# Node bins of 96 in groups of 768 edges, with the one-hot and its transposes a group ahead, in the message stage of a graph layer

**Profiler page.** One profiled execution on the slowest core, in us unless ns is written; L12 is line 12 of the kernel. 1 busy time (PEld: TensorE's weight loads), 2 busy tenths in 40 slices (PEclk: granted clock), 3 DMA queues, 4 the chain that ended last, 5 costly groups with the idle time before them and its releaser, 6 DMA issues. The chain is left out here.

```text
span 1853.5 us, 41718 instructions
## 1 busy us (share of the span) xinstructions
PE 1446.5 (78%) x8932; PEld 1083.6 (58%) x8932; DVE 1161.7 (63%) x4078; ACT 930.5 (50%) x2267; POOL 843.2 (45%) x849
## 2 busy tenths in 40 slices
PE   6888525058888888888888599889999999997893
PEld 2222113047667666677676377677777777776892
DVE  6777675447766676767775256666666666666451
ACT  6999900025555555555554245555656656555000
POOL 1001100456666666666661376566666666660000
PEclk9999995569999999999998689999999999999897
DMA  4555590157878887788886298889889989986999
GB/s 130 189 174 177 174 47 9 49 146 228 240 228 233 232 240 223 231 234 233 235 236 161 62 198 211 196 212 211 206 214 212 214 208 207 213 202 155 287 356 262
DMA packets 544771, 364.95 MB, mean 197 GB/s; under 512 B 404767, under 2 KB 505891, under 8 KB 544712
## 3 DMA queue, kind: packets, MB, share of 16 engines
q1 hardware_dynamic: 402678, 243.48, 50.3%
q0 software_dynamic: 28592, 58.30, 13.2%
q10 hardware_dynamic: 113442, 62.54, 12.6%
HBM read 203.90 MB, written 160.21 MB: 196 GB/s over the span
## 5 line engine op out<-in xcount | busy, mean ns | idle before, releaser
L1421 POOL DMA_INDIRECT gotmp<-h_tab,idxmp x400 | 412.8, 1032 | 332.6 <-DMA edge_rows<-gotmp 119.0
L1779 POOL DMA_INDIRECT gotmq<-pqy_tab,shared x395 | 404.9, 1025 | 274.8 <-DMA edge_rows<-gotmq 121.0
L1552 PE MATMUL ps_omp<-w_cat,htmp 97*128 97x288 f32 x784 | 223.6, 430 | 70.3 <-ACT htmp L1605 70.3
L1533 PE MATMUL ps_aggmp<-ermp,hotmp 96*128 96x97 f32 x1568 | 193.5, 278 | 67.2 <-DVE hotmp L1460 67.2
L1533 PEld LDWEIGHTS ps_aggmp<-ermp,hotmp 96*128 96x128 f32 x1568 | 195.9, 196 | 78.1 <-issue 67.4
L1552 PEld LDWEIGHTS ps_omp<-w_cat,htmp 97*128 97x128 f32 x784 | 144.9, 195 | 128.4 <-ACT htmp L1605 51.9
L1929 PE MATMUL ps_qmq<-qmq,hot_tmq 128*128 128x128 f32 x1264 | 183.7, 289 | 42.0 <-ACT hot_tmq L1991 39.1
L1929 PEld LDWEIGHTS ps_qmq<-qmq,hot_tmq 128*128 128x128 f32 x1264 | 153.6, 192 | 103.6 <-ACT hot_tmq L1991 90.7
L376 PE MATMUL ps_e<-x,w_e 4*96 4x500 f32 x200 | 177.6, 1057 | 39.2 <-DMA x<-in_ea_t 38.2
L1611 ACT ACTIVATE mommp<-mommp,eps 128x4 f32<-128x4 f32 x98 | 29.1, 297 | 332.5 <-DVE mommp L1494 328.1
L1845 DVE TENSOR_TENSOR accmq<-accmq,sqmq 128x384 f32<-128x384 f32 x158 | 88.0, 557 | 123.2 <-ACT sqmq L2003 120.5
(11 more groups left out here) (192 smaller groups left out, 2407.2 us busy)
## 6 DMA issues: line engine op xcount, KB each, us to landing
pqy_tab<-pqymp SPq DMA_DIRECT2D x98, 576.0 KB, 3.3
ermq<-edge_rows SPq DMA_DIRECT2D x632, 49.0 KB
ermp<-edge_rows SPq DMA_DIRECT2D x392, 73.5 KB
st_tab<-s_tmq ACTq DMA_DIRECT2D x79, 280.0 KB
s_tfin<-st_tab SPq DMA_DIRECT2D x79, 280.0 KB, 5.5
edge_rows<-gotmp SPq DMA_DIRECT2D x100, 196.0 KB
edge_rows<-gotmq ACTq DMA_DIRECT2D x79, 245.0 KB
qmq<-pqy_tab SPq DMA_DIRECT2D x79, 240.0 KB
```

Of the source, the lines that this page charges most:

```text
L1421: pool.indirect_dma_start(got[:, u, k, 0:C], None, v.h1_tab[:, :], bass.IndirectOffsetOnAxis(ap=idx[:, u, 0, k:k + 1], axis=0)).then_inc(g ...
L1533: m = pe.matmul(ps_agg[:, u * 512 + w * A1:u * 512 + (w + 1) * A1], hot[:, u, w * SLOTS + r, :], er[:, u, w, r * ROW:r * ROW + A1], start= ...
L1552: m = pe.matmul(ps_o[:, w * 512:w * 512 + 3 * C], ht[:, u, w * P:(w + 1) * P], v.w_cat[:, :], start=True, stop=True)
L1779: pool.indirect_dma_start(got[:, j % R, k, 0:C], None, p_rows[:, :], bass.IndirectOffsetOnAxis(ap=v.src3[:, c:c + 1], axis=0)).then_inc(ga ...
```

**Timings so far.**

| what | value |
|---|---|
| median time of 3 runs | 1857.43 us (1851.14 to 1868.14) |
| the profiled execution's own time | 1855.04 us |
| its span, first to last instruction | 1853.5 us |
| TensorE matmul busy | 1446.5 us (78%) |
| VectorE busy | 1161.7 us (63%) |
| ScalarE busy | 930.5 us (50%) |
| GpSimd busy | 843.2 us (45%) |
| packets moved by DMA | 544771, 364.95 MB |

**Computes.**

```python
h = relu(layernorm(x))
x = x + mean over incoming edges of h[src]          # to nodes dst
h = relu(layernorm(x))
node = batchnorm(relu(h @ W_node + b_node))
edge = batchnorm(relu(edge_attr @ W_edge + b_edge))
msg  = batchnorm(relu(concat(h[src], h[dst], edge) @ W_msg + b_msg))
x = x + segment_sum(msg, dst) + node
```

**Change tried.** Groups grow from 640 to 768 edges and nodes, so that there are 66 of them; bins grow from 80 to 96 nodes, still 8 to a group with windows of 128 edge rows. The sixth block of edge products goes into the unused end of a bank of `ps_q`, and VectorE adds it with an instruction of its own. The tile `y` has one buffer where it had two, with its load put behind the load of the rows, and `sq` moves into other memory. On all three engines the transposes of the one-hot for the next group are made within the step of the present one; VectorE makes the next group's one-hot at the start and in the middle of its step. In the finish, a group's output takes two banks, with three groups in flight in place of six. The plan's division by 80 becomes one by 96.

```diff
-GE = 5 * P
+GE = 6 * P
-BIN = 80
-BINS = N // BIN
+BIN = 96
+BINS = -(-N // BIN)
...
 def message_phase(nc, v):
-    assert GROUPS == STEPS * U + 1
+    assert GROUPS == STEPS * U
-    HW = BW * NB1 + A1 - NB1
+    HW = BW * NB1
+    FIRST = 5
+    EXTRA = HALF * C + WIDE - C
-        y = sb("y", [P, 2, WP2, C])
-        sq, acc = sb("sq", [P, HALF, C]), sb("acc", [P, HALF, C])
+        y = sb("y", [P, WP2, C])
+        sq, acc = v.squares, sb("acc", [P, HALF, C])
...
 (SyncE)
-                def load_q_y(i, u):
+                def load_q(i, u):
                     g = number(i, u)
                     sp_wait(q_mm, 2 * (g - 1))
                     sp.dma_start(q[0:BIN, u % 2, 0:BW * C]...
-                    sp_wait(y_done, g - 1)
+                def load_y(i, u):
+                    g = number(i, u)
+                    sp_wait(y_done, g)
...
                 def step(i):
-                    for u in groups(i):
+                    for u in range(U):
                         if exists(*at(i, u, 1)):
-                            load_q_y(*at(i, u, 1))
+                            load_q(*at(i, u, 1))
                         if exists(*at(i, u, LEAD2 - 1)):
                             edge_loads(*at(i, u, LEAD2))
                         if exists(*at(i, u, 2)):
                             load_rows(*at(i, u, 2))
+                        if exists(*at(i, u, 1)):
+                            load_y(*at(i, u, 1))
...
 (VectorE, finish_rows)
-                    rows = got[:, u % R, :, 0:C]
-                    dve.tensor_tensor(rows, rows, ps_f[:, 0:WP2 * C].rearrange("p (k c) -> p k c", k=WP2), ALU.add).then_inc(rows_ready, 1)
+                    rows, rest = got[:, u % R, 0:FIRST, 0:C], got[:, u % R, FIRST:WP2, 0:C]
+                    dve.tensor_tensor(rows, rows, ps_f[:, 0:FIRST * C].rearrange("p (k c) -> p k c", k=FIRST), ALU.add)
+                    dve.tensor_tensor(rest, rest, ps_q[:, EXTRA:EXTRA + (WP2 - FIRST) * C].rearrange("p (k c) -> p k c", c=C), ALU.add
+                                      ).then_inc(rows_ready, 1)
...
 (VectorE, step)
-                        if exists(*at(i, u, LEAD2 - 1)):
-                            finish_rows(*at(i, u, LEAD2 - 1))
-                        scale_y(i, u)
-                        add_q(i, u, 0)
-                        if not is_first(i, u):
-                            accumulate(*at(i, u, -1), 1)
-                        add_y(i, u)
                         if exists(*at(i, u, 1)):
                             relative(*at(i, u, 1))
                             one_hot(*at(i, u, 1), 0)
-                        add_q(i, u, 1)
-                        accumulate(i, u, 0)
+                        add_q(i, u, 0)
+                        if exists(*at(i, u, LEAD2 - 1)):
+                            finish_rows(*at(i, u, LEAD2 - 1))
                         if exists(*at(i, u, 1)):
                             one_hot(*at(i, u, 1), 1)
+                        if not is_first(i, u):
+                            accumulate(*at(i, u, -1), 1)
+                        add_q(i, u, 1)
+                        scale_y(i, u)
+                        add_y(i, u)
+                        accumulate(i, u, 0)
...
 (TensorE, edge_products, then step)
-                        m = pe.matmul(ps_f[:, k * C:k * C + WIDE], ef[:, k * P:(k + 1) * P], v.w_ef[:, :], start=True, stop=True)
+                        if k < FIRST:
+                            m = pe.matmul(ps_f[:, k * C:k * C + WIDE], ef[:, k * P:(k + 1) * P], v.w_ef[:, :], start=True, stop=True)
+                        else:
+                            c = EXTRA + (k - FIRST) * C
+                            m = pe.matmul(ps_q[:, c:c + C], ef[:, k * P:(k + 1) * P], v.w_ef[:, 0:C], start=True, stop=True)
...
-                        turn_hot(i, u, 0)
+                        expand_q(i, u, 0)
                         if not is_first(i, u):
                             aggregate(*at(i, u, -1), 1)
-                        expand_q(i, u, 0)
-                        turn_hot(i, u, 1)
+                        if exists(*at(i, u, 1)):
+                            turn_hot(*at(i, u, 1), 0)
                         if more:
                             edge_features(*more, 0)
                         expand_q(i, u, 1)
+                        if exists(*at(i, u, 1)):
+                            turn_hot(*at(i, u, 1), 1)
                         aggregate(i, u, 0)
                         if more:
                             edge_features(*more, 1)
                             edge_products(*more)
...
 (ScalarE, step)
-                        take_hot(i, u, 0)
+                        message(i, u, 0)
                         if last:
                             take_sums(*last, 1)
                             store_sums(*last)
                             square(*last, 1)
+                        if exists(*at(i, u, 1)):
+                            take_hot(*at(i, u, 1), 0)
                         if exists(*at(i, u, LEAD2 - 1)):
                             store_edges(*at(i, u, LEAD2 - 1))
-                        take_hot(i, u, 1)
-                        message(i, u, 0)
                         if more:
                             edge_relu(*more, 0)
+                        message(i, u, 1)
+                        if exists(*at(i, u, 1)):
+                            take_hot(*at(i, u, 1), 1)
                         if more:
                             edge_relu(*more, 1)
-                        message(i, u, 1)
                         square(i, u, 0)
                         take_sums(i, u, 0)
...
 def finish_phase(nc, v):
-    BANKS = 6
+    BANKS = 3
+    PER = WP2 // 2
-        ps_o = st.enter_context(nc.psum_tensor("ps_ofin", [P, BANKS * 512], F32))
+        ps_o = st.enter_context(nc.psum_tensor("ps_ofin", [P, BANKS * 2 * 512], F32))
...
```

More of the change, by code:

```diff
@@ L111, in program @@
         rows4 = keep("rows4", [P, 4 * C])
-        shared = keep("shared", [P, NODE_GROUPS * 3 * W])
-        kept = shared[:, :].rearrange("p (g k) -> p g k", k=3 * W)
+        shared = keep("shared", [P, 2 * EDGE_GROUPS * T + HALF * C])
+        kept = shared[:, 0:NODE_GROUPS * 3 * W].rearrange("p (g k) -> p g k", k=3 * W)
         tiles = EDGE_GROUPS * T
         src3, dst_f = shared[:, 0:tiles].bitcast(I32), shared[:, tiles:2 * tiles]
+        squares = shared[:, 2 * tiles:2 * tiles + HALF * C].rearrange("p (w c) -> p w c", c=C)
         grams = keep("grams", [C, 2, A1])
@@ L128, in program @@
         v.ea_n = ea_t
-        v.s_sum = s_sum
+        v.s_sum, v.squares = s_sum, squares
         v.bin_starts, v.src3, v.dst_f = bin_starts, src3, dst_f
@@ L586, in _ @@
                 assert n[0] == 13
[L588 to L591, removed]
+                link(dve.tensor_scalar(t1, dg, 5, None, shr))
+                link(dve.tensor_scalar(t1, t1, 683, None, ALU.mult))
+                dve.tensor_scalar(hi, t1, 16, None, shr)
+                link(dve.tensor_scalar(lo, t1, 11, LO - 1, shr, band))
                 dve.tensor_copy(hif, hi)
@@ L1637, in message_phase @@
     NODES = A1
-    HW = BW * NB1 + A1 - NB1
+    HW = BW * NB1
+    FIRST = 5
+    EXTRA = HALF * C + WIDE - C
+    assert NODES == NB1 and FIRST * C + WIDE - C <= 512 and EXTRA + (WP2 - FIRST) * C <= 512
     with ExitStack() as st:
@@ L1665, in message_phase @@
         gathered, rows_stored = ([sem(f"{n}{r}") for r in range(R)] for n in ("gathered", "rows_stored"))
-        q_in, y_in = ([sem(f"{n}{u}") for u in range(2)] for n in ("q_in", "y_in"))
+        q_in = [sem(f"q_in{u}") for u in range(2)]
+        y_in = sem("y_in")
         s_stored = sem("s_stored")
@@ L1693, in pipe @@
                 body(i)
-            for i in range(STEPS - 2, STEPS + 1):
+            for i in range(STEPS - 2, STEPS):
                 body(i)
-        def groups(i):
-            return range(1 if is_last(i, STEPS + 1) else U)
         def is_first(i, u):
@@ L1704, in is_end @@
         def is_end(i, u):
-            return is_last(i, STEPS + 1)
+            return is_last(i, STEPS) and u == U - 1
         with nc.Block() as block:
@@ L1725, in load_q_y @@
                                  ).then_inc(q_in[u % 2], 16)
-                    sp_wait(y_done, g - 1)
+                def load_y(i, u):
+                    g = number(i, u)
+                    sp_wait(y_done, g)
                     k = NWIN - WP2 * (GROUPS - 1) if is_end(i, u) else WP2
-                    sp.dma_start(y[:, u % 2, 0:k, :], v.pqy_tab[bass.ds(g * GE, k * P), 2 * C:3 * C].rearrange("(w p) c -> p w c", p=P)
-                                 ).then_inc(y_in[u % 2], 16)
+                    sp.dma_start(y[:, 0:k, :], v.pqy_tab[bass.ds(g * GE, k * P), 2 * C:3 * C].rearrange("(w p) c -> p w c", p=P)
+                                 ).then_inc(y_in, 16)
                 def load_rows(i, u):
@@ L1738, in load_rows @@
                     if not exists(*need):
-                        need = (STEPS, 0)
```

(76 more changed lines are left out.)

**Effect.** The edit cost 4.3% of the run time.

The changed kernel takes 1939.05 us (median of 4 runs, 1925.94 to 1943.74); the kernel before took 1855.01 us beside it. The ratio is 1.0429, with a 95% interval of 1.0353 to 1.0505: slower by 4.3%.

What follows compares the result with a forecast made beforehand. It took TensorE as nearest its limit, with GpSimd's gathers and the window loads close behind: 66 groups x 8.6 us = 568 us, 47 us less, plus a few from shorter end waits, giving about 1806 us (1780 to 1842).

Steps and rivals of the forecast that it cites:

- TensorE's work: Message stage, per group: the busy 7.16 us of a 7.79 us period becomes 7.7 us with wider groups.
- GpSimd's gathers: Message stage: 396 gathers of 1.03 us with some 0.3 us between two, about 8.0 us per group of six.
- SyncE's eight issues: Message stage, window loads: SyncE issues a group's eight loads in 3.97 us, and now waits for y in between.
- 8.6 us: Message stage: the period taken for a wider group; 66 x 8.6 = 568 us.
- the edge rows at the start of VectorE's step: VectorE, message stage: the new order wants these rows early; VectorE already waited 1.90 us for such rows.
- the wait of 35.6 us for the transposes: TensorE's expansion, mainly waiting for ScalarE's copy: making transposes a group ahead should remove most of it.
- 7.79 us: Message stage before: one group's repeat time (1299.63 to 1307.42), so 79 groups take about 615 us.
- the forecast gain: Message stage: 47 us less from 66 groups, and a few more from shorter waits at the ends.
- TensorE as nearest its limit: Message stage before: TensorE busy 505.37 of 550 us at full clock, with the DMA engines at 0.90.
- The strongest rival: Message stage: single y buffer and early rows chain issues, landing and VectorE's step; 9.7 us period, 1882 us; slower chance 0.08.
- the forecast 0.55 us: TensorE, message stage: estimated extra work per group from more products and the wider second feature.
- Setup, mean stage and finish: Stages outside the message stage: claimed to stay as they are.

**Why the prediction was wrong.**

**The main cause.** The new order of the one-hot slowed the kernel, not the wider groups. With bins of 80 and groups of 640 left as they were and the new order alone, the kernel took 1995.93 us, 1.0743 of the kernel before (1.0686 to 1.08). With bins of 96 and groups of 768 in about the old order (VectorE's sum of edge rows behind the first addition of q, ScalarE's store of them behind the ReLU) it took 1787.83 us, 0.9537 (0.9455 to 0.9619). Both together, the change itself, gave 1939.05 us, 1.0429.

**How the order costs.** VectorE now subtracts for the next group at the head of its step and there waits for the next group's edge rows (150.6 us in the trace after; 87.1 before, where the wait stood in the middle of the step, behind the first addition of q). Behind that wait, in VectorE's and ScalarE's fixed order, stand the addition of q, its ReLU, the sums and then the squares of the previous group's second half, and the squares release the buffer (of three) into which SyncE loads the group after. So the landing of one group's rows decides when the loads of the next begin. SyncE waited 106.7 of 400 us for these squares; in the same stretch before, the trace lists no wait of SyncE. In one group of the timeline after, the steps of the loop add up to 10.77 us, the whole period of that group. With the squares alone moved ahead of the ReLU the kernel took 1841.57 us, 0.9851 (0.9782 to 0.9921): that one place holds 5.8 of the 8.9 points between 1.0429 and 0.9537, about two thirds. (VectorE's sum of the squares also waits less then, 47.9 in place of 74.2 of 400 us; how much of the gain comes by that way was not separated.)

**The step that failed.** The prediction worked out TensorE's work (7.7 us), GpSimd's gathers (8.0 us) and SyncE's eight issues (3.97 us) per group, took 8.6 us, a little more than the largest, and multiplied by 66. It saw that the new order wants the edge rows at the start of VectorE's step, but gave that wait no term beyond the 0.6 us from 8.0 to 8.6. The period measured is 10.60 us (65 steps from 1096.9 to 1786.2 us). The largest engine's work is the period only if the buffers let the engines overlap. The loop through the released buffer sets a second bound, and the prediction did not go through what releases the edge rows. It also took the wait of 35.6 us for the transposes as gained: that wait went to 0.2 us, but it only moved, since TensorE then waited 125.9 us (8.0 before) for VectorE's one-hot ahead of the transposes.

For the wider groups without the new order the terms were near. There a period of 8.29 us was measured; TensorE was busy 382.83 of 400 us, about 7.93 us of a group, and GpSimd's gathers with the gaps between them filled 376.9 of 400 us (294.91 and 82.0), about 7.8 us. The base of the sum was a little low: 7.79 us came from one pair of steps, where the mean of 78 steps is 8.00. That alone would have made the forecast gain larger, not smaller.

**Which engine bounded.** The prediction named TensorE as nearest its limit because it was busy 505.37 of 550 us. What set the period of 8.00 us before is not shown. SyncE's queue fits it too; a timeline of it in the kernel before:
```profile
1309.53 0.34 SPq L1724 DMA_DIRECT2D qmq<-pqy_tab  x1
1310.12 0.39 SPq L1728 DMA_DIRECT2D ymq<-pqy_tab  x1
1310.86 0.31 SPq L1719 DMA_DIRECT2D eamq<-in_ea_t  x1
1312.88 3.98 SPq L1746 DMA_DIRECT2D ermq<-edge_rows  x8
```
The eight row loads of the group ahead began at 1305.20 us, so this round of SyncE took 7.68 us without a listed wait, of a mean period of 8.00. Such a round has eight windows whether a bin has 80 or 96 nodes, which would agree with 8.29 us for a fifth more edges. But with the wider groups in about the old order SyncE did wait, 25.9 of 400 us for the squares, while TensorE's busy time rose to 382.83 of 400 us (368.07 before) and GpSimd waited 15.2 us for stored rows (83.0 before). There TensorE and GpSimd are at least as near their limits as SyncE; no run separates the three. The DMA engines, at a share of 0.90 before, reached 1.06 in that kernel, so they still had room before. The Trainium skill ("Perfetto Trace Analysis", Identifying the Most-Contended Engine) says to work first on the engine with the highest occupancy, but that matmul busy time is not a good measure of how close TensorE is to its roofline. In the changed kernel no busy share led to the cause (TensorE was at 455.53 of 550 us, less than before); the list of SyncE's waits did.

**The strongest rival, half right.** The prediction's way to a slower kernel was a chain of SyncE's issues, the landing and VectorE's step, with 9.7 us per group and 1882 us, at a chance of 0.08. The chain was there and longer (10.60 us), but through the squares and the rows' buffer, not through the single y buffer: without any work on y the changed kernel still took 1924.01 us, 1.0348 (1.0291 to 1.0406).

**What was right.** Wider groups gain: 4.6% in about the old order. The reason given, that the work per bin comes 66 times in place of 79, fits TensorE's busy time, which rose only from about 7.36 to 7.93 us of a group (estimated from 368.07 and 382.83 of 400 us), near the forecast 0.55 us. Setup, mean stage and finish were to stay as they were; behind the last subtraction the spans differ by 3.3 us, ahead of the first by 18.8 us, an unknown part of it spread between executions.

**What stays open.** Some 3 points between the kernel with the squares first (0.9851) and the one with the old order (0.9537). With VectorE's first addition of q moved ahead of the one-hot as well the ratio was 0.9879 (0.9821 to 0.9937), and with y moved ahead too 0.9865 (0.9787 to 0.9944), so neither holds them. Nor do the two main runs add up: the order alone costs 7.4% on groups of 640, but takes the groups of 768 from 0.9537 to 1.0429. With squares and addition first, TensorE waited 50.4 of 400 us ahead of the transposes for VectorE's one-hot, with the old order 1.7 us; the transposes a group ahead are thus the next suspect, and they were not tried by themselves. TensorE's clock is another: from 1200 to 1600 us it was granted at 1.00 with the old order, 0.93 with the squares first and 0.95 with squares and addition first. In that last kernel, from 1157 to 1615 us, the 11 groups below full clock took 10.72 us on average, the other 38 took 8.95. A long wait lengthens a group and can be followed by a lower clock, so which of the two is the cause is not shown.

**What to carry to other kernels.**

Before work is moved a stage ahead, follow what releases the buffer that the moved work waits for: if that release stands behind the work in some engine's fixed order, the landing of one load sets the start of the next, and the period can become the sum of that loop, whatever the busy shares say. Go through the loop in the timeline (issue, landing, each step up to the release) and compare its sum with the work per group. And list what the issuing queue waits for: here that list, empty before and led by the squares after, pointed at the loop, which no busy time did. When a wait is taken away, look for it one step earlier before counting it as gained.

**What the runs showed of the hardware.**

TensorE ran slower after some of its waits. In the kernel after, it stood idle 2.52 us ahead of the transposes; the timeline of TensorE, and the granted clock (third number from the end) of the stretch before the wait, of the one that follows it and of a later one:
```profile
1306.71 1.12 PE L1931 MATMUL ps_tmq<-ident,hotmq 128*97 128x128 f32 x4 [2.52 <-DVE hotmq L1839]
1307.76 1.59 PE L1910 MATMUL ps_efmq<-eamq,w_e 32*96 32x384 f32 x2
1309.28 2.08 PE L1942 MATMUL ps_qmq<-qmq,hot_tmq 128*128 128x128 f32 x8
```
```profile
1302.00:1304.00 2.00, 2.00 (x22) 2.00 (x20) 0.56 (x1) 0.50 (x3) 0.00 (x0) 1.00 0.86 150
1306.70:1311.00 4.30, 4.29 (x14) 2.89 (x15) 2.25 (x6) 2.58 (x6) 3.28 (x3) 0.51 0.67 156
1313.40:1319.00 5.60, 5.60 (x38) 4.21 (x38) 3.20 (x11) 2.45 (x7) 3.14 (x4) 0.98 0.80 169
```
The clock was 1.00 (2.4 GHz) before the wait and 0.51 (the level of 1.2 GHz) in the 4.3 us after it: a half of the expansion took 2.08 us there and 1.16 us at 1318.89, at the full clock. The Trainium skill ("TensorE: Matmul & The Clock Gate", Part 1) calls half rate the default and activity what lifts it. The trace agrees: the rate was halved after the idle 2.52 us, and it was back at 0.98 in the stretch from 1313.40 us, after TensorE had been busy 4.29 of the 4.30 us from 1306.70.

This is not the main cause. The slow half of the expansion is the second, which is not among the steps of the loop, and two successive groups of this kernel took 10.77 us each, one with the clock at 0.68 and one with it at 1.00:
```profile
1305.68:1316.45 10.77, 9.74 (x46) 7.59 (x47) 5.78 (x15) 5.05 (x12) 6.31 (x7) 0.68 0.88 197
1316.45:1327.22 10.77, 8.78 (x68) 7.10 (x67) 5.68 (x15) 5.00 (x12) 6.71 (x7) 1.00 0.81 179
```
From 1157 to 1614 us, counted from subtraction to subtraction, the 22 groups below full clock took 10.70 us on average, the 21 at full clock 10.56.
